# Output projection of a cross attention: softmax sums as rows, or as columns after turning the query tiles

**Profiler page.** How to read it: one execution, slowest core, us unless ns; L and a number is a source line. 1 busy time by engine, 2 the same in 40 slices (tenths; PEclk the granted TensorE clock), 3 DMA queues, 4 the chain that set the end, 5 groups by cost and what they waited for, 6 DMA issues and landing times. The chain is left out here.

```text
span 2263.7 us, 28383 instructions
## 1 busy us (share of the span) xinstructions
PE 1908.2 (84%) x11706; PEld 991.1 (44%) x11706; DVE 1149.8 (51%) x1358; ACT 913.3 (40%) x1200; POOL 75.2 (3%) x88
## 2 busy tenths in 40 slices
PE   6999997654696588899999999999999998994734
PEld 3344443334464222244454444443544444652522
DVE  4755661634011233355545564554754547874467
ACT  1144446012110211145555455552655545652524
POOL 5000000000102000000000000000000000000000
PEclk9799998776798799999999999999999999997856
DMA  5303221202342200000000000000000000000010
GB/s 158 92 10 97 82 87 56 61 14 80 111 146 88 68 19 28 19 10 20 10 19 10 19 10 20 10 19 10 19 10 19 10 10 1 1 1 14 1 38 19
DMA packets 41937, 86.04 MB, mean 38 GB/s; under 512 B 7192, under 2 KB 26267, under 8 KB 40396
## 3 DMA queue, kind: packets, MB, share of 16 engines
q1 hardware_dynamic: 38828, 64.26, 9.3%
q0 software_dynamic: 2976, 19.93, 2.5%
HBM read 66.74 MB, written 12.06 MB: 35 GB/s over the span
## 5 line engine op out<-in xcount | busy, mean ns | idle before, releaser
L1909 DVE TENSOR_TENSOR a_acc<-a_acc,a_slot 128x1024 f32<-128x1024 f32 x216 | 261.3, 1220 | 351.7 <-ACT a_slot L1824 351.6
L1847 DVE TENSOR_REDUCE a_best_c<-a_duo 128x2 f32<-128x1024 f32 x256 | 300.8, 1218 | 185.8 <-PE a_duo L1679 185.8
L1679 PE MATMUL a_duo<-a_keys,a_query 64*128 64x512 f32 x1024 | 245.1, 598 | 32.0 <-ACT a_value L1786 21.7
L1689 PE MATMUL a_duo<-a_query,a_keys 64*128 64x256 f32 x2048 | 256.0, 389 | 6.1 <-DVE a_duo L1900 5.2
L1833 ACT ACTIVATE a_duo<-a_shift 128x1024 f32<-128x1024 f32 x202 | 207.9, 1029 | 126.1 <-DVE a_best_c L1847 118.0
L1824 ACT ACTIVATE a_slot<-a_duo 128x1024 f32<-128x1024 f32 x224 | 217.1, 1021 | 71.2 <-PE a_duo L1689 71.2
L1651 PE MATMUL a_duo<-a_ctxT,a_wk 128*64 128x512 f32 x1024 | 242.0, 596 | 1.1 <-PEq L1493 1.1
L1656 PE MATMUL a_duo<-a_wv,a_ctxT 128*64 128x512 f32 x1024 | 240.4, 592 | 0.0
L1689 PEld LDWEIGHTS a_duo<-a_query,a_keys 64*128 64x128 f32 x2048 | 187.2, 186 | 109.3 <-issue 83.5
L1703 PE MATMUL a_out<-a_slot,a_value 128*64 128x256 f32 x1792 | 218.7, 386 | 5.3 <-ACT a_slot L1824 5.3
L1441 DVE TENSOR_REDUCE b_best<-b_duo 128x2 f32<-128x1024 f32 x128 | 151.3, 1221 | 126.0 <-PE b_duo L1268 125.6
(11 more groups left out here) (342 smaller groups left out, 1698.6 us busy)
## 6 DMA issues: line engine op xcount, KB each, us to landing
a_ctxT<-ctx_t_in SPq DMA_DIRECT2D x32, 512.0 KB, 3.2
b_lead<-ctx_in POOLq DMA_DIRECT2D x8, 1536.0 KB, 7.0
e_win<-L_ffn_W_in_in SPq DMA_DIRECT2D x8, 1024.0 KB, 6.4
b_ctxT<-ctx_t_in SPq DMA_DIRECT2D x8, 512.0 KB, 6.2
b_kp<-b_ku SPq DMA_DIRECT2D x64, 64.0 KB, 2.5
e_wout<-L_ffn_W_out_in SPq DMA_DIRECT2D x8, 512.0 KB, 7.0
b_lead<-mask_1x1xSxS_fk_in POOLq DMA_DIRECT2D x2, 1536.0 KB, 7.5
inputs<-r_zero SPq DMA_DIRECT2D x1, 2560.0 KB, 7.5
```

The source lines that it names most:

```text
L1679: mm = pe.matmul(item_duo(t, q)[:, o * CH:(o + 1) * CH], query[rows, g, b * S + q * P:b * S + (q + 1) * P], keys[rows, g, ch * CH:(ch + 1) ...
L1689: mm = pe.matmul(set_duo(turn(b, k), at)[:, o * 512 + i * S:o * 512 + (i + 1) * S], keys[rows, g, k * P:(k + 1) * P], query[rows, g, b * S ...
L1847: dve.tensor_reduce(best_c[:, ch, first + q:first + q + 5:4], item_duo(t, q)[:].rearrange("p (o n) -> p o n", o=2), AX.X, ALU.max).then_in ...
L1909: dve.tensor_tensor(acc[:, at, :], acc[:, at, :], probabilities(b, k, at), ALU.add).then_inc(summed, 1)
```

**Old kernel.**

| what | before |
| --- | --- |
| median of three executions | 2261.36 us (2260.06 to 2261.66) |
| the profiled execution's own time | 2265.31 us |
| its span | 2263.7 us |
| mean granted clock of TensorE | 0.918 of full speed |
| busy TensorE (matmul) / VectorE / ScalarE | 1908.2 us / 1149.8 us / 913.3 us |
| VectorE, 420 to 446 us of the span | 25.58 of 26.00 us busy |
| TensorE, 420 to 446 us of the span | 18.85 of 26.00 us busy, granted clock 0.83 |
| ScalarE, 398 to 454 us of the span | 0.00 us busy |

**Reference program.**

```python
def _L0_xattn_ref(q, k, v, mask, wq, bq, wk, bk, wv, bv, wo, bo):
    # D_MODEL = 256, NUM_HEADS = 16, DEPTH = 16
    qh = _split_heads(q @ wq + bq)
    kh = _split_heads(k @ wk + bk)
    vh = _split_heads(v @ wv + bv)
    logits = jnp.einsum('bhqd,bhkd->bhqk', qh, kh) * inv_sqrt_dk
    logits = logits + mask * -1000000000.0
    attn = jax.nn.softmax(logits, axis=-1)
    out = jnp.einsum('bhqk,bhkd->bhqd', attn, vh)
    out = out.transpose(0, 2, 1, 3).reshape(q.shape[0], -1, D_MODEL)
    return out @ wo + bo
...
x = x + _L0_xattn_ref(_layernorm(x, axis=-1), ctx_1024, ctx_1024, mask_1x1xSxS2_fk1, ...)
```

**Patch.** Turned query tiles.

A tile of 128 queries is turned by four transposes, so that each query has a row with 16 strips of 32 columns, and the sum is column 16 of each strip. VectorE takes the reciprocal of 128x16 sums and writes the 16 values of each head, scaled, as a dense row of 256. Two transposes turn that row back, ScalarE copies it out of PSUM, and two matmuls with the dense weights project it, with the one-row matmul for the bias as before. The value bias goes through the weights once and is added to the output bias. The loads are split by batch, the clearing on GpSimd is gone, and tiles follow each other two ahead.

```diff
-def project_heads(c, H, o_rows, sum_rows, b_v, w_o, b_o, x_from, x, ones, tag):
+def project_heads(c, o_rows, b_v, w_o, b_o, x_from, x, ident, ones, tag):
...
-            sp.dma_start(o[:], o_rows.ap().rearrange("b p n -> p b n")).then_inc(o_in, 16)
...
-            sp.dma_start(bo[:], b_o.rearrange("(a n) -> a n", a=1)).then_inc(w_in, 16)
-            if small:
-
-                sp.wait_ge(cleared, 2)
-                for j in range(4):
-                    sp.dma_start(wo[32 * j:32 * j + 16, :, :],
-                                 w_o.rearrange("(g j d) n -> j d g n", j=4, d=16)[j]).then_inc(w_in, 16)
-                    sp.dma_start(bv[32 * j:32 * j + 16, :],
-                                 b_v.rearrange("(g j d) -> j d g", j=4, d=16)[j],
-                                 allow_slow_non_contiguous=True).then_inc(w_in, 16)
...
+            sp.dma_start(o[:, 0, :], o_rows.ap()[0]).then_inc(o_in[0], 16)
+            sp.dma_start(wo[:], w_o.rearrange("(k p) n -> p k n", p=P)).then_inc(w_in, 16)
+            sp.dma_start(bv[:], b_v.rearrange("(k p) -> p k", p=P), allow_slow_non_contiguous=True).then_inc(b_in, 16)
+            sp.dma_start(bo[:], b_o.rearrange("(a n) -> a n", a=1)).then_inc(b_in, 16)
+            sp.dma_start(o[:, 1, :], o_rows.ap()[1]).then_inc(o_in[1], 16)
             sp.dma_start(x[:], x_from.rearrange("(t p) d -> p t d", p=P)).then_inc(x_in, 16)
+            for b in range(2, B):
+                sp.dma_start(o[:, b, :], o_rows.ap()[b]).then_inc(o_in[b], 16)
...
         @block.tensor
         def _(pe):
...
+            def turn(t):
+                if t % QT == 0:
+                    pe.wait_ge(o_in[t // QT], 16)
                 for g in range(4):
                     at = g * S + t % QT * P
-                    pe.matmul(ps[t][:, 0:D], on[:, t // QT, at:at + P], wo[:, g, :], start=g == 0, stop=False)
-                pe.matmul(ps[t][:, 0:D], ones[0:1, :], bo[:], start=False, stop=True).then_inc(projected, 1)
+                    mm = pe.transpose(ps[t][:, g * P:(g + 1) * P], o[:, t // QT, at:at + P], ident[:])
+                mm.then_inc(turned, 1)
+
+            def turn_back(t):
+                pe.wait_ge(scaled, t + 1)
+                for k in range(KT):
+                    mm = pe.transpose(ps[t][:, k * P:(k + 1) * P], on[:, t, k * P:(k + 1) * P], ident[:])
+                mm.then_inc(back, 1)
+
+            def project(t):
+                pe.wait_ge(dense, t + 1)
+                for k in range(KT):
+                    pe.matmul(ps[t][:, D:2 * D], onT[:, t, k, :], wo[:, k, :], start=k == 0, stop=False)
+                pe.matmul(ps[t][:, D:2 * D], ones[0:1, :], bsum[:], start=False, stop=True).then_inc(projected, 1)
+
+            turn(0)
+            turn(1)
+            pe.wait_ge(w_in, 16)
+            pe.wait_ge(b_in, 32)
+            for k in range(KT):
+                mm = pe.matmul(ps[NT - 1][0:1, 0:D], bv[:, k:k + 1], wo[:, k, :], start=k == 0, stop=k == KT - 1)
+            mm.then_inc(biased, 1)
+            for t in range(NT):
+                turn_back(t)
+                if t + 2 == NT - 1:
+                    pe.wait_ge(bias_made, 1)
+                if t + 2 < NT:
+                    turn(t + 2)
+                if t == 0:
+                    pe.wait_ge(bias_made, 1)
+                project(t)
+
+        @block.scalar
+        def _(act):
+            for t in range(NT):
+                act.wait_ge(back, t + 1)
+                act.activation(onT[:, t], ps[t][:, 0:D].rearrange("p (k n) -> p k n", k=KT), ACT.Copy).then_inc(dense, 1)
 
         @block.vector
         def _(dve):
...
-                    dve.reciprocal(inv[:, i // 2, cols], ps[i][:]).then_inc(inverted, 1)
...
+            def scale(t):
+                dve.wait_ge(turned, t + 1)
+                heads = ps[t][:].rearrange("p (h r) -> p h r", h=H)
+                dve.reciprocal(inv[:, t, :], heads[:, :, dh]).then_inc(inverted, 1)
+                dve.wait_ge(inverted, t + 1)
+                dve.tensor_tensor(on[:, t, :].rearrange("p (h d) -> p h d", h=H), heads[:, :, 0:dh],
+                                  inv[:, t, :].unsqueeze(2).broadcast_to([P, H, dh]), ALU.mult).then_inc(scaled, 1)
+
+            def add(t):
                 dve.wait_ge(projected, t + 1)
-                dve.tensor_tensor(x[:, t, :], ps[t][:, 0:D], x[:, t, :], ALU.add).then_inc(added, 1)
+                dve.tensor_tensor(x[:, t, :], ps[t][:, D:2 * D], x[:, t, :], ALU.add).then_inc(added, 1)
+
+            scale(0)
+            scale(1)
+            dve.wait_ge(biased, 1)
+            dve.tensor_tensor(bsum[:], ps[NT - 1][0:1, 0:D], bo[:], ALU.add).then_inc(bias_made, 1)
+            for t in range(2, NT):
+                scale(t)
+                if t == 2:
+                    dve.wait_ge(x_in, 16)
+                add(t - 2)
+            add(NT - 2)
+            add(NT - 1)
...
```

More of the change, by code:

```diff
@@ L873, in _ @@
             choose(pe, run)
-def project_heads(c, H, o_rows, sum_rows, b_v, w_o, b_o, x_from, x, ones, tag):
+def project_heads(c, o_rows, b_v, w_o, b_o, x_from, x, ident, ones, tag):
     nc = c.nc
[L879 to L882, removed]
+    o_in = [c.sem(f"{tag}o_in{b}") for b in range(B)]
+    w_in, b_in, x_in = c.sem(tag + "w_in"), c.sem(tag + "b_in"), c.sem(tag + "x_in")
+    turned, inverted, scaled, back, dense = (c.sem(tag + n) for n in ("turned", "inverted", "scaled", "back", "dense"))
+    biased, bias_made, projected, added = (c.sem(tag + n) for n in ("biased", "bias_made", "projected", "added"))
     W = 4 * S
+    H, dh = 16, 16
     with ExitStack() as s:
@@ L888, in project_heads @@
         o = sb("o", [P, B, W])
[L889 to L893, removed]
-        if small:
-            pick = sb("pick", [P, P])
-        else:
-            sums = sb("sums", [P, B, W])
+        inv = sb("inv", [P, NT, H])
+        on = sb("on", [P, NT, D])
+        onT = sb("onT", [P, NT, KT, P])
+        wo = sb("wo", [P, KT, D])
+        bo, bsum = sb("bo", [1, D]), sb("bsum", [1, D])
@@ L898, in project_heads @@
+        bv = sb("bv", [P, KT])
         ps = [s.enter_context(nc.psum_tensor(f"{tag}ps{i}", [P, 512], F32)) for i in range(8)]
         block = s.enter_context(nc.Block())
-        NW = 9 if small else 2
         @block.sync
         def _(sp):
-            sp.dma_start(o[:], o_rows.ap().rearrange("b p n -> p b n")).then_inc(o_in, 16)
-            if not small:
-                sp.dma_start(sums[:], sum_rows.ap().rearrange("b p n -> p b n")).then_inc(o_in, 16)
-            sp.dma_start(bo[:], b_o.rearrange("(a n) -> a n", a=1)).then_inc(w_in, 16)
-            if small:
-                sp.wait_ge(cleared, 2)
-                for j in range(4):
-                    sp.dma_start(wo[32 * j:32 * j + 16, :, :],
-                                 w_o.rearrange("(g j d) n -> j d g n", j=4, d=16)[j]).then_inc(w_in, 16)
-                    sp.dma_start(bv[32 * j:32 * j + 16, :],
-                                 b_v.rearrange("(g j d) -> j d g", j=4, d=16)[j],
-                                 allow_slow_non_contiguous=True).then_inc(w_in, 16)
-            else:
-                sp.dma_start(wo[:], w_o.rearrange("(g p) n -> p g n", p=P)).then_inc(w_in, 16)
-            sp.dma_start(x[:], x_from.rearrange("(t p) d -> p t d", p=P)).then_inc(x_in, 16)
@@ L971, in _ @@
-            dve.wait_ge(x_in, 16)
-            for t in range(NT):
-                dve.wait_ge(projected, t + 1)
-                dve.tensor_tensor(x[:, t, :], ps[t][:, 0:D], x[:, t, :], ALU.add).then_inc(added, 1)
+            def scale(t):
[5 more added lines that the diff above has]
+                                  inv[:, t, :].unsqueeze(2).broadcast_to([P, H, dh]), ALU.mult).then_inc(scaled, 1)
@@ L2966, in perceiver @@
                 x = tile_of_rows(middle, "x1")
-                project_heads(c, 16, o_rows, None, a["L0_xattn_bv"], a["L0_xattn_wo"], a["L0_xattn_bo"], x_in, x, ones, "p0_")
+                project_heads(c, o_rows, a["L0_xattn_bv"], a["L0_xattn_wo"], a["L0_xattn_bo"], x_in, x, ident, ones, "p0_")
         if 2 in stages:
```

**Forecast.** VectorE bounds the block before, TensorE after. From a pipeline start near 405.5 us, eight tiles take 22.5 us; the block ends at 431, saving 22.3 us, less a few tenths for semaphores: 2239.4 us, between 2233 and 2247.

**After the run.** New time over old: 0.9884, so faster.

The changed kernel takes 2237.18 us (median of four, 2233.89 to 2240.04) against 2261.51 us for the kernel before: ratio 0.9884, 95% interval 0.9868 to 0.9900, faster by 24.3 us.

The account below looks back on a forecast made before the run.

Parts of the forecast that it names:

- The main cause: In the block, VectorE sets the pace; eight reciprocals of 3.36 us, 26.9 us together, are most of its work.
- That nothing runs beside the block, so that its loss comes off the end: Nothing else runs beside this block, so whatever it loses comes off the kernel's end; 22.3 us saved.
- The start: Block's start: first turn near 401 us; eight transposes at 0.22 us and the bias product bring the pipeline to about 405.5.
- The tile: TensorE per tile: six transposes at 0.22 us, six matmul instructions at 0.25 us, 2.8 us; ScalarE's copy hidden.
- The clock: TensorE's tiles: block ends near 429 us at the high clock, near 439 at the low; 431 taken, some tiles low.
- That VectorE falls to about 1.2 us a tile: VectorE in the block: reciprocal over 16 columns instead of 512, some 1.2 us a tile, so TensorE sets the pace.
- The other side, every hand-over serial at the low clock, 7 us a tile: Slower case: serial hand-overs, about 7 us a tile, block ending near 460, kernel 2268 us; chance of slower 0.02.
- Six more semaphores cost a few tenths: Clearing six more semaphores gives back a few tenths of a us of the saving.

**Why the prediction was right, and which of its terms were off.**

**The main cause.** The block's pace was set by VectorE, and 26.8 of its 44.3 us from first reciprocal to last addition were eight reciprocals over full 128x512 tiles, in which each sum stood on all 32 rows of its strip. Turned, a tile has its queries on the 128 rows and only 16 columns of sums, and each reciprocal takes 0.26 us instead of 3.35 us. With the reciprocals alone left out of the kernel before, the block went from 55.7 to 39.0 us. With the full width alone put back into the changed kernel, the block went from 31.3 to 42.7 us. So the reciprocal's width is worth 11.4 us of the 24.4 as one steps back from the changed kernel, and the reciprocal as a whole 16.7 us as one starts from the kernel before; it is the largest single cause.

**Where the rest came from.** The new order of loads alone, in the kernel before, brought the block to 50.5 us (5.2 us less), because VectorE started 6.0 instead of 11.4 us after the first load. That gain and the reciprocal's do not add up: both together gave 38.0 us, for by then TensorE was the limit. Projecting between the spreads brought 37.0 us. The last 5.7 us are mainly TensorE's work: with strips it was busy 31.4 us in the block, with turned tiles and dense weights 25.9 us. The transposes that the change adds are less work than the spreads and the padded halves of the matmuls that it removes; this is read from the two sums, as no run changed that alone.

**That nothing runs beside the block, so that its loss comes off the end.** Right: the block lost 24.4 us, and the median 24.3 us.

**The start.** The first turn was forecast 3.4 us after the first load; measured 3.5 us. The tiles were to follow each other from 7.9 us on; measured 7.3 us. The eight transposes and the bias product were put at 3.6 us together and took 3.75 us; the forecast of 7.9 us holds another 0.9 us for which it has no term, and which did not come.

**The tile.** It was forecast as six transposes and six matmul instructions on TensorE, 2.8 us at the high clock, with ScalarE's copy hidden; measured 2.60 us, but not for the reason given. Two things were wrong in this step. The transposes were sized at 0.22 us from a row of the next norm, where TensorE came out of 13.7 us of idleness and was granted 0.55; in the pipeline, at 1.00, four take 0.60 us. And ScalarE's copy is not hidden behind the turn of a later tile: the turn is hidden behind the copy. In the changed kernel a tile with a turn takes 2.60 us (409.00 to 411.59) and the seventh, which has none left to do, takes 2.60 us as well (419.39 to 421.99): TensorE stands still for 0.47 us there until the copy is done. The path of a tile is turn back, copy, project. That the size came out within 0.2 us is in part luck: the four transposes of the turn, 0.9 us of the forecast, add nothing to the path, and the wait for the copy, which was put at nothing, belongs to it.

**The clock.** The forecast allowed 2 us for some tiles at the low clock. Measured: the first tile took 3.61 us and the last 4.43 us, 2.8 us over two high tiles. The six between ran at 1.00. On balance the block was forecast at 33.4 us and took 31.3 us: 0.6 us less at the start, 1.7 us less in eight tiles at the high clock, 0.8 us more for the tiles at the low one, and 0.6 us that the forecast added in rounding its end up. The forecast of 2239.4 us was 2.2 us above the median. The most mis-sized term is the tile.

**That VectorE falls to about 1.2 us a tile.** Right: 0.26, 0.42 and 0.42 us, 1.1 us together.

**The other side, every hand-over serial at the low clock, 7 us a tile.** It did not come, but the low clock was near. With all tiles turned ahead of the projections the tile cost 4.31 us for five of eight tiles and the block took 45.1 us.

**Six more semaphores cost a few tenths.** Right: the gap from the last addition to the norm grew from 7.81 to 8.19 us. The kernels before with the loads split by batch, which have three more, had 8.00 us, so it is 0.06 us each.

The Trainium skill, page "VectorE: DVE Perf Modes", section "First, the fixed hardware budget", describes the reciprocal as an iterative divide in hardware with a repeat count of 8. Its price in the traces is in line with that, though no run here shows the repeats themselves: from 16 to 512 columns it grew from 0.258 to 3.35 us, 6.2 ns a column, where the multiplication of 512 columns as a whole took 0.69 us.

**What to carry to other kernels.**

Before a reciprocal (or any dear VectorE operation) is taken, count how many of its elements differ (here one in 32): bring the distinct ones into few columns, even at the price of transposes on an engine with room, and broadcast the result in the multiplication. When a limit is taken away, two gains measured one by one do not add up, because the next engine takes over; ask what that engine does per tile. In a pipeline whose tiles wait for a copy on another engine, put a later tile's independent work into that wait even if it looks as if it cost nothing to do it elsewhere: here that made the difference between 31.3 and 45.1 us, 7.7 of them by the earlier start and 6.1 by the clock.

**What was not expected of the hardware.**

Moving 24 transposes out of the pipeline, where they cost no time, made the tiles slower: TensorE's granted clock fell from its high level, 1.00, to 0.50 at 419.2 us, after three tiles with 0.47 us of standing still in each, and a tile went from 2.60 to 4.31 us. In the changed kernel the clock was 1.00 for the five tiles that had a turn of another tile in that place. It was still 1.00 for the sixth, which had none and stood still for 0.47 us, and it fell right behind that tile, at 421.99 us. Transposes as such are not what keeps the clock up: with the reciprocal left out of the kernel before, eight tiles without any ran at 1.00 for 20.3 us, and there TensorE did not stand still. So the standing still is the likelier cause, though no run changed it alone.

The Trainium skill, page "TensorE: Matmul & The Clock Gate", section "A second HAM failure mode: psum-queue depth-cycling", tells of a kernel in which short standstills between groups of matmuls made the clock go down and up. The run with all tiles turned first agrees as far as the fall goes, 0.93 to 0.50; in its 21.8 us behind the fall the clock did not come back. Section "Part 4: PE-mode transpose" of the same page says that the full clock does not engage for transposes in TensorE's transpose mode. Here the stretch from 406.39 to 421.99 us, whose tiles have two to six transposes beside six matmul instructions, was granted 1.00 throughout: in this mixture the transposes did not keep the clock down. Sixteen transposes alone, from 408.29 us on in the run with all tiles turned first, fit the sentence: the clock was granted 0.92 over their first 0.91 us and 0.50 over the 2.10 us behind, with TensorE busy all the time, though 2.46 us of idleness lay ahead of them.
